# First normalisation of the layer-1 chunks: from ScalarE to VectorE

### What does this kernel compute?

```python
for l in range(2):
    out_self = x @ Ws[l] + bs[l]
    neigh = x[row] @ Wn[l] + bn[l]
    logits = x[col] @ Wa[l, :D] + neigh @ Wa[l, D:] + ba[l]
    score = sigmoid(logits)[:, None]
    agg = segment_sum(neigh * score, col);  ssum = segment_sum(score, col)
    h = gelu(out_self + agg / (ssum + 1e-6)) + x
    x = (h - mean(h)) * rsqrt(var(h) + 1e-5) * gamma[l] + beta[l]
x = layernorm(x_input + x)
x = layernorm(x + relu(segment_sum(edge_weight * (x @ kernel)[dst], src) + bias))
```

### Which lines change?

In layer 1, ScalarE no longer normalises the rows of a chunk the first time (five activations with `nmr` as bias and `rstd` as scale, at offset 15). VectorE does it in the part `gamma`, at offset 17, with five `tensor_scalar` operations (minus mean, times inverse root, both taken from columns by pointer), and then waits for its own result before it multiplies by gamma. `norm_ok` is then counted up in layer 0 alone, so the wait for it in `spread` stays for chunks 5 and 6 only. Layer 0 and the last output are as they were.

```diff
@@ scalar_part
+            if l:
+
+                return
             act.wait_ge(spread_ok, c + 1)
             for k in range(JT):
                 t = j * JT + k
@@ vector_part
             elif kind in ("spread", "spread2"):
                 marked(dve)
-                if c >= NJ + 2:
+                if c in (NJ, NJ + 1):
 
                     dve.wait_ge(norm_ok, c - 1)
                 aggregate(dve, c % 2, JT, mark, marked)
@@ vector_part
             elif kind == "gamma":
-                dve.wait_ge(norm_ok, c + 1)
+                if l == 0:
+                    dve.wait_ge(norm_ok, c + 1)
+                else:
+                    dve.wait_ge(spread_ok, c + 1)
+                    for k in range(JT):
+                        last = nc.vector.tensor_scalar(y[:, k, :], y[:, k, :], mv[:, c % 2, k, 0:1], rstd[:, c % 2, k:k + 1], ALU.subtract, ALU.mult)
+                    mark(last)
+                    marked(dve)
                 mark(nc.vector.tensor_tensor(y, y, gam[:, l, :].unsqueeze(1).to_broadcast([P, JT, D]), ALU.mult))
```

### What does the profiler show before the change?

How to read it: one execution, slowest core, us unless ns; L and a number is a source line. 1 busy time by engine, 2 the same in 40 slices (tenths; PEclk the granted TensorE clock), 3 DMA queues, 4 the chain that set the end, 5 groups by cost and what they waited for, 6 DMA issues and landing times.

```text
span 871.8 us, 21233 instructions
## 1 busy us (share of the span) xinstructions
PE 727.9 (83%) x8662; PEld 624.2 (72%) x8662; DVE 755.5 (87%) x1140; ACT 550.5 (63%) x981; POOL 88.0 (10%) x82
## 2 busy tenths in 40 slices
PE   4454978778786799999889984899999999999992
PEld 4434977768786789899788874777776777777761
DVE  2798999899999877767897889889999999999846
ACT  1257667867767677777968763675555655555545
POOL 1783000100100000000110012000000000000003
PEclk9775899899999899999999995899999999999996
DMA  8510000000000020000000000000000000000003
GB/s 218 121 28 16 2 1 2 2 2 2 1 2 2 2 59 2 15 2 1 1 1 2 1 1 2 2 2 2 2 2 0 0 0 0 0 0 2 2 1 77
DMA packets 15686, 12.56 MB, mean 14 GB/s; under 512 B 2944, under 2 KB 14345, under 8 KB 15484
## 3 DMA queue, kind: packets, MB, share of 16 engines
q1 hardware_dynamic: 12207, 8.65, 4.2%
q0 software_dynamic: 2080, 1.69, 0.8%
q10 hardware_dynamic: 1322, 1.13, 0.5%
HBM read 9.03 MB, written 2.40 MB: 13 GB/s over the span
## 4 chain that ended last, share of the span: by engine, by line
PE 43%; DVE 38%; ACT 8%; issue 6%; POOL 2%; DMA 2%; SPq 0%; DVEq 0%; ACTq 0%
DVE hot L1155 16%; PE ps L773 14%; PE ps L637 11%; DVE score_bufs L1172 10%; PE ps L753 7%; PE ps L762 6%; DVE nb L1315 2%; PE ps L616 2%; DMA arena<-in_edge_weight_dram 2%; ACT score_bufs L935 2%; DVE stats L1219 1%; POOL rstd L550 1%; ACT xs L947 1%; DVE xa L1326 1%; ACT L935 1%
## 5 line engine op out<-in xcount | busy, mean ns | idle before, releaser
L637 PE MATMUL ps<-nb,score_bufs 125*125 125x129 f32 x2500 | 317.9, 282 | 62.9 <-DVE score_bufs L1172 61.6
L637 PEld LDWEIGHTS ps<-nb,score_bufs 125*125 125x125 f32 x2500 | 295.2, 192 | 79.8 <-DVE score_bufs L1172 67.2
L1155 DVE TENSOR_TENSOR hot<-edge_pairs,iota 128x3200 f16<-128x3200 bf16 (+1 forms) x252 | 319.1, 1311 | 16.4 <-PE ps L616 9.1
L935 ACT ACTIVATE score_bufs<-ab,nb 125x625 f32<-125x625 f32 x250 | 197.7, 819 | 48.4 <-PE ps L637 47.6
L1172 DVE TENSOR_TENSOR score_bufs<-score_bufs,arena 125x625 f32<-125x625 f32 x250 | 194.1, 802 | 37.1 <-ACT score_bufs L935 36.4
L773 PE MATMUL ps<-arena,hcur 125*128 125x500 f32 (+1 forms) x350 | 146.4, 544 | 0.2 <-ACT arena L1014 0.2
L1014 ACT COPY arena<-ps 125x500 f32<-125x500 f32 (+1 forms) x175 | 85.9, 537 | 82.6 <-PE ps L762 82.1
L1006 ACT ACTIVATE arena<-ps 125x450 f32<-125x450 f32 x189 | 90.1, 528 | 54.6 <-PE ps L753 54.2
L921 ACT CAST arena<-ps 125x450 uint8<-125x450 f32 x189 | 84.6, 528 | 60.8 <-PE ps L616 60.8
L753 PEld LDWEIGHTS ps<-nb,hot 128*128 128x128 f16 x3150 | 94.9, 97 | 27.4 <-issue 17.0
L753 PE MATMUL ps<-nb,hot 128*128 128x50 f16 x3150 | 98.0, 186 | 17.5 <-DVE nb L1315 11.2
(11 more groups left out here) (126 smaller groups left out, 399.0 us busy)
## 6 DMA issues: line engine op xcount, KB each, us to landing
so<-in_x_dram SPq DMA_DIRECT2D x1, 1400.0 KB
xs<-in_x_dram SPq DMA_DIRECT2D x1, 1400.0 KB
out_dram<-so SPq DMA_DIRECT2D x6, 224.0 KB
hot<-in_x_dram SPq DMA_DIRECT2D x1, 1120.0 KB
arena<-in_dst_dram SPq DMA_DIRECT2D x2, 350.0 KB
arena<-in_src_dram SPq DMA_DIRECT2D x1, 350.0 KB
arena<-in_edge_weight_dram SPq DMA_DIRECT2D x1, 350.0 KB
edge_numbers<-arena ACTq DMA_DIRECT2D x1, 350.0 KB
```

The lines of the kernel that those rows point to most:

```text
L637: last = pe.matmul(ps[0:P, SUM_BANK[c] + k // 3, (k % 3) * (D + 1):(k % 3 + 1) * (D + 1)], SC[n % RING][:, k * P:(k + 1) * P], nbl[:, r, 0 ...
L935: nc.scalar.activation(SC[n % RING], ab[:, j * JC:(j + 1) * JC], ACT.Sigmoid, bias=NB[l][:, r, B:B + 1]).then_inc(B_s, 1)
L1155: return nc.vector.tensor_tensor(to.rearrange("q w (v u) -> q w v u", u=2), at.rearrange("q (w u) -> q w u", u=2).unsqueeze(2).to_broadcas ...
```

### What were the times without the change?

| | |
|---|---|
| median of 3 runs | 876.46 us (875.26 to 877.42) |
| the profiled execution | 873.58 us, its span 871.8 us |
| TensorE matmul busy | 727.9 us (83%) |
| VectorE busy | 755.5 us (87%) |
| ScalarE busy | 550.5 us (63%) |
| GpSimd busy | 88.0 us (10%) |

### What happened to the run time?

The kernel needs nearly the same time, 0.23% more.

The changed kernel takes 878.38 us (median of 20 runs, 875.34 to 881.43) against 876.18 us (20 runs, 874.71 to 878.57). The ratio is 1.0023, with a 95% interval of 1.0015 to 1.0032: a small but measured loss of about 2.0 us (1.3 to 2.8).

What follows compares the result with a forecast made beforehand. It saw no single limit: VectorE where chunks' parts stand between the steps, elsewhere mostly TensorE. Terms +1.4, -0.4 and +0.65 us made about +1.6 us, taken as +0.8 us for TensorE's ring slack: 877.3 us, between 873.8 and 880.5 us.

Steps and rivals of the forecast that it cites:

- The class: Whole kernel: time within 0.3% of before, chance 0.59; faster by over 0.3% had 0.15, slower by over 0.3% had 0.26.
- the discount for the ring: TensorE's ring of four buffers: its slack swallows part of the summed +1.6 us, so +0.8 us was taken.
- VectorE's price: Each of five chunks: 1.36 us of added VectorE operations plus 0.1 us waiting for its own result, about 1.45 us.
- ScalarE's share at chunk 5: Overlap of chunks 5 and 6: only chunk 5's removed ScalarE work shortens the path, by 1.5 us, against +2.9 us added.
- Chunks 7 and 8: The stall before the next sigmoid goes, 1.45 us of VectorE work comes back behind it: -0.2 us each, -0.4 us together.
- Chunk 9: Ending: VectorE normalises until about 534.5 us, where gamma began at 533.84 us: +0.65 us, idle 0.79 us paying the rest.
- The strongest way to the other side: Chunks 5, 7 and 8 each return over 2 us, added work fits VectorE's idle 2.3 us: 873 us; faster class 0.15.

### Why was the prediction right on the whole, and short by a microsecond?

**The outcome and its cause.** The forecast was 877.3 us, a little slower, within 0.3%. Measured were 878.38 us and a ratio of 1.0023. The main cause is the stretch in which the parts of chunks 5 and 6 lie over each other. It grew by 2.29 us: VectorE pays both added normalisations in full, 2.83 us, and gets back only 0.54 us for the ScalarE work that went. The price of a normalisation on VectorE was the same at every chunk, 1.40 to 1.42 us. What differed was the return: 1.56, 1.54 and 0.87 us at chunks 7, 8 and 9, but 0.54 us for chunks 5 and 6 together, since VectorE had hardly stood still for ScalarE there. With these two chunks alone moved, the kernel lost 2.1 us (ratio 1.0024, 1.0011 to 1.0037), as much as with all five. With chunks 7, 8 and 9 alone moved it was unchanged (0.9998, 0.9984 to 1.0011).

The class (within 0.3%, 2.6 us to either side) would have held for a change of nothing as well. The forecast rise of 0.8 us lies below the measured interval of 1.3 to 2.8 us. Two terms were wrong, both towards too small a loss: the return at chunk 5 and the discount for the ring.

**VectorE's price, taken as 1.36 us for the operations and 0.1 us for the wait for their result, about 1.45 us a chunk: right.** Having VectorE do the five operations on top of ScalarE's cost 2.82 us for chunks 5 and 6 together and 1.40, 1.42 and 1.40 us for chunks 7, 8 and 9: 1.40 us each, of which 1.36 us are the operations and 0.04 us the wait for their result.

**ScalarE's share at chunk 5, estimated at 1.5 us: the term that was mis-sized, 0.54 us measured.** The prediction gave no row for its 1.5 us; at chunks 7 and 8 it took the length of the ScalarE work on the chain of waits (1.64 us) for what its removal would give, and 1.5 us is close to that. It made chunks 5 and 6 a net +1.4 us, where +2.29 us was measured. The chain of the kernel before does run through the ScalarE normalisation (L947), the next sigmoid block (L935) and its multiplication by the counts (L1172; start us, us, what):

```profile
427.90 0.40 POOL nmr L552
428.32 1.04 ACT xs L947 x3
...
429.50 0.86 ACT xs L947 x2
430.36 0.72 ACT score_bufs L935
431.10 0.81 DVE score_bufs L1172
```

But VectorE had other parts to do meanwhile, and the timeline shows how long it stood still at the end of that chain, in brackets:

```profile
431.10 0.81 DVE L1172 TENSOR_TENSOR score_bufs<-score_bufs,arena 125x625 f32<-125x625 f32 x1 [0.43 <-ACT score_bufs L935]
```

0.43 us of idle time is near the 0.54 us that leaving the operations out gave; the 0.11 us between them is not explained. At chunk 6's normalisation VectorE did not stand still at all. The chain of the kernel after shows the other side: from 424.8 to 452.6 us it stays on VectorE, apart from pieces of up to 0.56 us put down to issue, and both new groups (L1241) stand in it:

```profile
434.30 0.71 DVE score_bufs L1175
435.01 1.29 DVE xs L1241 x5
436.32 0.83 DVE xs L1244
...
443.09 0.71 DVE score_bufs L1175
443.81 1.29 DVE xs L1241 x5
445.12 0.83 DVE xs L1244
```

**Chunks 7 and 8, forecast at -0.2 us each: right, -0.15 us each.** Here ScalarE's stall did starve VectorE: in the kernel before VectorE stood idle for 2.15 us behind chunk 7's normalisation, since the scores came late (L947 is the normalisation, L1172 the next multiplication of scores).

```profile
471.99 2.04 ACT L947 ACTIVATE xs<-xs,nmr,rstd 125x128 f32<-125x128 f32 x5 [0.60 <-POOL nmr L552]
...
474.76 1.53 DVE L1172 TENSOR_TENSOR score_bufs<-score_bufs,arena 125x625 f32<-125x625 f32 x2 [2.15 <-ACT score_bufs L935]
```

Not all of the 2.15 us was ScalarE's doing. With the normalisation left out on both engines, VectorE still waited 0.50 us for scores at this place (L1175 is the same multiplication in that kernel):

```profile
473.47 0.81 DVE L1175 TENSOR_TENSOR score_bufs<-score_bufs,arena 125x625 f32<-125x625 f32 x1 [0.27 <-ACT score_bufs L935]
474.51 0.81 DVE L1175 TENSOR_TENSOR score_bufs<-score_bufs,arena 125x625 f32<-125x625 f32 x1 [0.23 <-ACT score_bufs L935]
```

So 1.65 us of idle time went, and the stretch was 1.56 us shorter. VectorE's own operations take 1.40 us of that back: gamma, beta and the second residual follow closely, and the chain of the kernel after runs through VectorE there.

**Chunk 9, forecast at +0.65 us: right in kind, +0.52 us.** VectorE paid 1.40 us; with ScalarE's operations went 0.87 us, of which 0.79 us were VectorE's idle time before gamma. Whether all of the 0.52 us reaches the end is open: to the first product of the third aggregation the stretch grew by 0.53 us in the changed kernel and by 0.13 us with chunks 7 to 9 alone moved, and an unchanged ending differed by 0.29 us between two traces.

**The discount for the ring of four buffers, from +1.6 to +0.8 us: wrong.** The prediction halved its sum because the ring would swallow part of it. No part of VectorE's added work was swallowed: each normalisation lengthened its stretch by 1.40 to 1.42 us, 1.36 us of it the operations themselves. In the stretch of chunks 5 and 6 TensorE's waits for VectorE's scores rose from 4.3 to 6.8 us, so the ring held no finished block for it. I read it so: four buffers give slack to an engine that is late once, and where VectorE works without a pause they are soon emptied. No run changed the number of buffers, so this reading is not tested. The measured terms give +2.29 - 0.15 - 0.15 + 0.52 = +2.51 us, against about 2.0 us (1.3 to 2.8) by the times. Each engine's cost is the same to 0.03 us whether the other engine's operations are there or not, so the two can be added.

**The strongest way to the other side, 873 us, did not come about.** It needed over 2 us back at each of chunks 5, 7 and 8, and VectorE's added work hidden in its idle time. They gave 0.54, 1.56 and 1.54 us, and none of the added work was hidden: the chunks paid 1.40 to 1.42 us each.

### What carries over to other kernels?

Work moved between engines is to be priced at the place where it lands: where the chain of waits runs through the receiving engine, it costs its full length there. What it gives back is near the idle time that the giving engine had caused on the receiver: 0.43, 1.65 and 0.79 us of idle time went here at chunks 5, 7 and 9, and the gains were 0.54, 1.56 and 0.87 us. It is not the length of the work on the chain (1.9 us at chunk 5), nor all the idle time seen in front of one operation (2.15 us at chunk 7), for part of that can have another cause. Where two groups of work overlap, look at each stretch apart: the same move gained 0.15 us at a chunk alone and lost 2.29 us at two chunks laid together. Cut two traces at the same events before comparing them, since this pair was 2.28 us apart before the first changed instruction ran.

### What did the runs show of the hardware?

Many small operations cost more than one long one over the same elements. Five normalisations of 128 elements took VectorE 1.36 us (0.27 us from one to the next), while one `tensor_tensor` over all 640 elements took 0.82 us; on ScalarE the five took 2.04 us and the gelu over 640 elements 0.74 us. The Trainium skill, VectorE: DVE Perf Modes, in the section on the TRN2 errata, says that operations reading SBUF pay a fixed extra latency per instruction and that many small tiles pay it each time; the figures above agree with that on both engines, but they compare operations of different kinds, so they do not isolate such a term. The same section's formula for an fp32 `tensor_tensor` add, (N + 151)/0.96 ns, gives an estimate of 0.824 us for 640 elements; the residual adds of that length took 0.82 us in the trace.

I had not expected the costs to be so repeatable: in the stretches with a granted clock of 1.00, unchanged stretches of different runs agree to 0.01 us, while the ending, with clocks of 0.68 and 0.69, moved by 0.29 us without any change.
